# Matmuls of zeros into an open accumulation bank, beside the eight-chunk state scan

## The chip, the cores and the metric

One Trainium2 chip, all 8 NeuronCores, one program for all of them. Two cores share an image: the odd one works on the image turned by 180 degrees, and each stores half of the tokens. The metric is device time in microseconds (us) of the slowest core. Below, PE is TensorE, DVE is VectorE, ACT is ScalarE, POOL is GpSimd, SP is the queue of SyncE.

## The reference

Four layers on four images of 96 channels and 64x64 points. Layer 0 is a windowed selective scan in four directions (windows of 8x8 = 64 points, 192 inner channels, 16 states); layer 1 is a sparse 25x25 convolution on four channels; layers 2 and 3 are linear attention and a feed-forward block in quantised numbers. The change touches layer 0:

```
xz = xh @ in_proj_w                         # xh: layer norm of the window's points
xc = silu(conv3x3(xc) + conv_b)
x_dbl = einsum(xs, x_proj_w)                # xs: four directions; gives ranks, B and C
delta = softplus(dts @ dt_w + dt_b)
h = h * exp(delta * A) + (delta * u) * B    # at each of 64 points of a window
y = einsum(h, C) + D * u                    # summed over the four directions
y = layernorm(y) * silu(z);  out = y @ out_proj_w
```

## The kernel before

**Tiling.** Layer 0 runs in eight chunks of eight windows, T = 512 points on the free axis. A chunk has NS = 32 steps: four directions times eight pairs of states. The 192 channels by two states of a step lie in three tiles of 128 partitions by 512 points. Names are written chunk.step: 3.25 is step 25 of chunk 3.

**A step s, in the main lists of the engines.**
- PE copies the C row of the step onto all partitions (`c_bank`, line 394), adds the weighted states of step s - 3 (LAG = 3) to the open banks `y_a` and `y_b` (line 425: two matmuls into `y_a` every step, two into `y_b` in every second), and copies the B row of step s + 1 (`b_bank`, line 411). The C copy waits for ACT's copy of the C bank before; the B copy waits until DVE has read the B bank of step s.
- DVE multiplies by B (`drive`, line 748, two instructions) and scans (line 761, two instructions), with `decay` from ACT.
- ACT makes the decays of step s + 1 (line 579, three instructions) and copies `c_bank` to `c_all` (line 586).
- POOL weights the states with C (line 852).

**Beside work.** The rest of layer 0 for the next chunk (MEAN and VAR of the layer norm, the 3x3 convolution CONV_A and CONV_B in three parts of three taps each, RANK, PROJ, the gates GATE_A and GATE_B, six units `dt` of delta) and for the chunk before (`post`: JOIN joins the halves of y, 0 and 1 are the norm, 2 the output) is dealt out by the table `STEPS_OF`: each engine does its part behind its main work of that step, in the order of its queue. For PE the table has, among others, ("prep", CONV_A) at steps 1 to 3, JOIN at 3, `post` 0 at 6, GATE_A at 24, GATE_B at 25 and MEAN at 26; for DVE `post` 0 at 6 and MEAN at 26. All of it shares one bank, `work`.

**y_a.** The first add of a chunk (in step 3) opens `y_a`, the last one of a chunk stands in step 2 of the next; ACT reads the bank in between (lines 666 and after, step 2).

After layer 0 the token block (layers 1 to 3) runs; the change leaves it as it is.

Of the kernel before, what the change touches and what calls it, by code (L numbers as in the profile page):

```python
# [1 line left out]

# [5 lines left out]
BF16 = mybir.dt.bfloat16  # L8
# [14 lines left out]
T = NP * L  # L23
# [17 lines left out]
NS = len(STEPS)  # L41
# [4 lines left out]
LAG = 3  # L46
# [24 lines left out]
MEAN, VAR, CONV_A, CONV_B, RANK, PROJ, GATE_A, GATE_B = range(8)  # L71
USES = 8
TAPS_OF = ((0, 1, 2), (3, 4, 5), (6, 7, 8))
# [30 lines left out]
PARTS = {engine: sorted(((step, what, n, part) for (what, n), steps in places.items() for part, step in enumerate(steps) if step is not None),  # L104
                        key=lambda place: place[0]) for engine, places in STEPS_OF.items()}

START = [("prep", 0, n) for n in (MEAN, VAR, CONV_A, CONV_B, RANK, PROJ)] + [("dt", 0, 0), ("dt", 0, 1)] + [
    ("prep", 0, GATE_A), ("prep", 0, GATE_B), ("prep", 1, MEAN), ("prep", 1, VAR)]

# [10 lines left out]
def space_block(nc, d, image, chunks):  # L120

    with ExitStack() as ctx:
        sb = lambda n, s, t=F32: ctx.enter_context(nc.sbuf_tensor(n, s, t))
        ps = lambda n, s: ctx.enter_context(nc.psum_tensor(n, s, F32))
        sem = lambda n: ctx.enter_context(nc.semaphore(n))
# [4 lines left out]
        sel_b = sb("sel_b", [96, N, 128], BF16)  # L130
        gbl = sb("gbl", [C, 2])

        w_aug = sb("w_aug", [C + 1, 2 * DN])
        w_tap = sb("w_tap", [C + 1, 2, 9, 128])
        w_proj_a = sb("w_proj_a", [DA, K, 2, 32])
# [65 lines left out]
        y_a = ps("y_a", [128, T])  # L201
        y_b = ps("y_b", [128, T])
        work = ps("work", [128, T])
# [3 lines left out]
        image_in = [sem(f"image_in{c}") for c in range(0, CHUNKS, LOAD)]  # L207
        stat_step, root_done, acted_done, acted_out = sem("stat_step"), sem("root_done"), sem("acted_done"), sem("acted_out")

        setup_pe, setup_dve, setup_act, setup_pool = sem("setup_pe"), sem("setup_dve"), sem("setup_act"), sem("setup_pool")  # L210
        prep_loaded, post_loaded, stored = sem("prep_loaded"), sem("post_loaded"), sem("stored")
        b_ready, c_ready, y_added = sem("b_ready"), sem("c_ready"), sem("y_added")
# [32 lines left out]
        def at(c, per, n):  # L245

            return c * per + n
# [14 lines left out]
        def run(name, main, work_part):  # L262

            beside = PARTS[name]
            for what, c, n in START:
                for part in range(len(STEPS_OF[name].get((what, n), ()))):
# [107 lines left out]

        @block.tensor
        def _(pe):
            pe.wait_ge(const_first, 16 * NFIRST)
            pe.wait_ge(setup_dve, 5)

# [3 lines left out]
            def main(c, s):  # L383
                if s is None:
                    for r in range(NS - LAG, NS):
                        add(c - 1, r)
                    return
                k, n = STEPS[s]
                if not (c or s):
                    pe.wait_ge(setup_dve, 9)  # L390
                    choose_b(0, 0)
                if s or c:
                    pe.wait_ge(c_copied, at(c, NS, s))
                pe.matmul(c_bank[:, :], sel_b[:, NPAIRS + n, :], rows[:, k, :], start=True, stop=True).then_inc(c_ready, 1)  # L394
                if s >= LAG:
                    add(c, s - LAG)
                elif c:
                    add(c - 1, NS + s - LAG)

                if s + 1 < NS:  # L400
                    choose_b(c, s + 1)
                elif c + 1 < chunks:
                    choose_b(c + 1, 0)

            def choose_b(c, s):
                k, n = STEPS[s]
                if s or c:
                    pe.wait_ge(driven, at(c, NS, s))
                if n == 0:
                    pe.wait_ge(rows_copied[k], at(c, ROWS, ROWS))  # L410
                pe.matmul(b_bank[:, :], sel_b[:, n, :], rows[:, k, :], start=True, stop=True).then_inc(b_ready, 1)  # L411

            def add(c, s):

                k, n = STEPS[s]
                if s == 0 and c:
                    pe.wait_ge(post_act, at(c - 1, QA, EVACUATED_A))
                pe.wait_ge(weighted, at(c, NS, s + 1))

                def fold_into(dst, s, t):  # L420
                    src = hs[:, at(c, NS, s) % STATES, t, :]
                    if STEPS[s][0] % 2:
                        src = src.rearrange("p (w j i) -> p w j i", w=NP, j=PS)
                        dst = dst.rearrange("p (w i j) -> p w j i", w=NP, j=PS)
                    return pe.matmul(dst, fold[:, :], src, start=s < 1 + (t == TILES - 1), stop=t < TILES - 1 and s == NS - 1,  # L425
                                     skip_group_check=True)

                if s == SKIP_A:
                    pe.matmul(y_a[:, :], skip_a[:, :], xs[:, c % 2, 0, :], start=False, stop=False, skip_group_check=True)

                if s == SKIP_B:
                    pe.matmul(y_b[0:DB, :], skip_b[:, :], xs[0:DB, c % 2, 2, :], start=False, stop=False, skip_group_check=True)
                for t in range(TILES - 1):
                    fold_into(y_a[t * DB:(t + 1) * DB, :], s, t)

                if s % 2:
                    if s == 1 and c:
                        pe.wait_ge(post_act, at(c - 1, QA, EVACUATED))
                    for r in (s - 1, s):
                        fold_into(y_b[r % 2 * DB:(r % 2 + 1) * DB, :], r, TILES - 1).then_inc(y_added, 1)  # L440
# [87 lines left out]
            def work_part(what, c, n, part):  # L528
# [4 lines left out]
                else:  # L533
                    post(c, n)

            run("tensor", main, work_part)

        @block.scalar
# [285 lines left out]

        @block.gpsimd
        def _(pool):
            pool.memset(margin, 0.0).then_inc(cleared, 1)
            pool.memset(pad[:, :, :, :], 0.0).then_inc(setup_pool, 1)
            pool.memset(decay[:, :, :, :, :], 0.0).then_inc(setup_pool, 1)
# [653 lines left out]
def program(nc, d, chunks=CHUNKS):  # L1483
    with nc.sbuf_tensor("image", [C, IMG], F32) as image:
        space_block(nc, d, image, chunks)
        token_block(nc, d, image)
# [47 lines left out]
```

## Time and profile before

| | |
|---|---|
| device time, three runs | 1626.41 us median (1626.22 to 1642.85) |
| the profiled execution | 1625.25 us, span of its slowest core (7) 1623.5 us |
| spans of the eight cores | 1615.9 to 1623.5 us |
| mean granted TensorE clock of the cores | 0.789 to 0.798 |
| busy share: DVE, POOL, PE, ACT | 87%, 78%, 75%, 62% |
| chunks 0 to 7 on core 7: first drive to last scan | 81.30 to 1430.90 us |

All times of the trace are of core 7 and count from the start of its span. [...] A chunk between the first and the last takes 170.6 us, from first drive to first drive.

### The profile page before, as it was taken

What the parts mean: (1) busy time and instruction counts of PE and PEld (TensorE: products, weight loads), DVE (VectorE), ACT (ScalarE), POOL (GpSimd) and SP (SyncE); (2) the same over time, 40 slices, a digit from 0 to 9 for tenths busy, and PEclk for the clock granted to TensorE, in tenths of its full rate; (3) what the DMA queues carried; (4) which work ended last, traced back from release to release, by engine and by line L of the source; (5) the groups of instructions that cost most, each with busy time, mean ns of one, the idle gap of its engine ahead of it and who ended that gap; (6) DMA issues with size and microseconds to landing.
All of it is one profiled execution on the core that took longest, in us unless ns stands there. A gap on an engine that the chain in (4) does not pass through costs nothing. (4 is left out here: it accounts for less than half of the span.)

```text
span 1623.5 us, 12406 instructions; the slowest of 8 cores (1615.9 to 1623.5 us)
## 1 busy us (share of the span) xinstructions
PE 1218.7 (75%) x3330; PEld 327.2 (20%) x3330; DVE 1416.4 (87%) x1266; ACT 1006.0 (62%) x1703; POOL 1267.0 (78%) x573
## 2 busy tenths in 40 slices
PE   4677778877877787877877788778877676662986
PEld 1122112211221121211221122112211111110432
DVE  2199999999999999999999999999999999934374
ACT  3476667666566757675766666667676665422583
POOL 3289998989799989988898888998989888631352
PEclk9678768886888678877987788877886876765997
DMA  5212121212112212121121212121212121002000
GB/s 143 57 36 52 31 55 34 52 26 59 35 33 48 46 28 52 26 59 39 29 49 31 67 27 52 32 55 34 52 26 59 34 41 38 1 5 56 1 1 20
DMA packets 28544, 65.72 MB, mean 40 GB/s; under 512 B 7701, under 2 KB 12153, under 8 KB 28346
## 3 DMA queue, kind: packets, MB, share of 16 engines
q1 hardware_dynamic: 28474, 64.93, 17.5%
q8 instruction: 27, 0.44, 0.1%
q14 instruction: 43, 0.35, 0.1%
HBM read 8.81 MB, written 2.55 MB: 7 GB/s over the span
## 5 line engine op out<-in xcount | busy, mean ns | idle before, releaser
L852 POOL TENSOR_TENSOR hs<-hs,c_all 128x1536 f32<-128x1536 f32 x256 | 882.7, 3448 | 160.3 <-DVE hs L761 142.3
L761 DVE TENSOR_TENSOR_SCAN hs<-decay,drive 128x1024 f32<-128x1024 f32 (+1 forms) x512 | 866.6, 1731 | 0.8 <-ACT decay L579 0.8
L579 ACT ACTIVATE decay<-dd,a_neg 128x504 f32<-128x504 f32 x768 | 491.9, 703 | 309.4 <-DVE hs L761 309.0
L748 DVE TENSOR_TENSOR drive<-dd,b_bank 128x1024 f32<-128x1024 f32 (+1 forms) x512 | 461.0, 944 | 16.5 <-PE b_bank L411 16.0
L425 PE MATMUL y_a<-hs,fold 128*64 128x512 f32 x1024 | 356.2, 782 | 4.3 <-POOL hs L852 3.9
L411 PE MATMUL b_bank<-rows,sel_b 96*128 96x512 bf16 x256 | 119.4, 467 | 233.7 <-DVE drive L748 231.2
L425 PE MATMUL y_b<-hs,fold 128*64 128x512 f32 x512 | 186.1, 816 | 0.0
L394 PE MATMUL c_bank<-rows,sel_b 96*128 96x512 bf16 x256 | 117.7, 460 | 68.3 <-ACT c_all L586 65.5
L586 ACT ACTIVATE c_all<-c_bank 128x512 f32<-128x512 f32 x256 | 147.6, 576 | 16.8 <-PE c_bank L394 16.6
L466 PE MATMUL work<-pad,w_tap 97*128 97x512 f32 x270 | 155.2, 722 | 2.9 <-POOL pad L861 2.9
L411 PEld LDWEIGHTS b_bank<-rows,sel_b 96*128 96x128 bf16 x256 | 25.3, 99 | 525.8 <-DVE drive L748 452.9
L425 PEld LDWEIGHTS y_a<-hs,fold 128*64 128x64 f32 x1024 | 58.8, 157 | 119.7 <-issue 106.5
L466 PEld LDWEIGHTS work<-pad,w_tap 97*128 97x128 f32 x270 | 62.1, 231 | 65.3 <-issue 64.1
L425 PEld LDWEIGHTS y_b<-hs,fold 128*64 128x64 f32 x512 | 48.2, 181 | 110.6 <-issue 108.6
L498 PE MATMUL work<-dts,w_dt 32*128 32x512 f32 (+1 forms) x96 | 68.2, 797 | 2.7 <-DVE yln L780 1.5
L394 PEld LDWEIGHTS c_bank<-rows,sel_b 96*128 96x128 bf16 x256 | 25.9, 101 | 213.9 <-ACT c_all L586 144.3
L649 ACT ACTIVATE ex<-work 128x512 f32<-128x512 f32 x48 | 28.4, 592 | 58.8 <-PE work L498 32.8
L898 POOL TENSOR_TENSOR low<-low,ex 128x512 f32<-128x512 f32 x46 | 58.3, 1268 | 1.0
L906 POOL TENSOR_TENSOR stage<-stage,xs 128x512 f32<-128x512 f32 x46 | 58.7, 1275 | 0.0
L903 POOL TENSOR_TENSOR stage<-stage,low 128x512 f32<-128x512 f32 x46 | 58.5, 1272 | 0.0
L900 POOL TENSOR_TENSOR stage<-lg,stage 128x512 f32<-128x512 f32 x46 | 58.4, 1270 | 0.0
L1369 POOL TENSOR_TENSOR xa<-xa,tok_rs 96x512 f32<-96x512 f32 x16 | 20.7, 1297 | 44.3 <-ACT tok_rs L1298 44.3
(182 smaller groups left out, 1121.5 us busy)
## 6 DMA issues: line engine op xcount, KB each, us to landing
dd<-stage SPq DMA_DIRECT2D x192, 256.0 KB, 4.4
rows<-parts SPq DMA_DIRECT2D x96, 32.0 KB, 1.9
image<-in_x SPq DMA_DIRECT2D x4, 384.0 KB, 7.4
act_scratch<-hs SPq DMA_DIRECT2D x1, 1536.0 KB, 7.9
hact<-act_scratch SPq DMA_DIRECT2D x8, 192.0 KB, 2.6
hprep<-act_scratch SPq DMA_DIRECT2D x7, 192.0 KB, 2.4
strips<-field_scratch SPq DMA_DIRECT2D x4, 286.0 KB, 5.3
tokens_out<-tok_out SPq DMA_DIRECT2D x4, 192.0 KB, 2.2
```

The lines of the kernel that those rows point to most:

```text
L394: pe.matmul(c_bank[:, :], sel_b[:, NPAIRS + n, :], rows[:, k, :], start=True, stop=True).then_inc(c_ready, 1)
L411: pe.matmul(b_bank[:, :], sel_b[:, n, :], rows[:, k, :], start=True, stop=True).then_inc(b_ready, 1)
L425: return pe.matmul(dst, fold[:, :], src, start=s < 1 + (t == TILES - 1), stop=t < TILES - 1 and s == NS - 1, skip_group_check=True)
L466: i = pe.matmul(bank[:, :], w_tap[:, t, m, :], pad[:, :, m // 3:m // 3 + PS, m % 3:m % 3 + PS], start=m == 0, stop=m == 8)
L498: pe.matmul(work[:, :], w_dt[ranks, v, :], dts[ranks, :], start=True, stop=True).then_inc(dt_full, 1)
L579: i = act.activation(dst[:, :, lo:hi], src[:, :, lo:hi], ACT.Exp, scale=a_neg[:, k, t, n:n + 1])
L586: act.activation(c_all[:, at(c, NS, s) % CRING, :], c_bank[:, :], ACT.Copy).then_inc(c_copied, 1)
L748: dve.tensor_tensor(drive[:, tiles, :], dd[:, place_no(c, k) % PLACES, tiles, 1, :], b_bank[:, :].rearrange("p (o t) -> p o t", o=1).broad ...
L761: dve.tensor_tensor_scan(dst, dec, drv, 0.0, ALU.mult, ALU.add).then_inc(scan_done, 1)
L852: pool.tensor_tensor(r, r, c_all[:, at(c, NS, s) % CRING, :].rearrange("p (o t) -> p o t", o=1).broadcast_to([128, TILES, T]), ALU.mult).t ...
L903: pool.tensor_tensor(tile[:, 0, :], tile[:, 0, :], low[:, n % 2, :], ALU.add).then_inc(dt_pool, 1)
L906: pool.tensor_tensor(tile[:, 1, :], tile[:, 0, :], xs[:, c % 2, 2 if kind else k % 2, :], ALU.mult).then_inc(dt_pool, 1)
```

## The change

A tile of zeros, `zeros` (128 by 2, BF16), is set by POOL ahead of everything else; PE waits for it once at the start. PE's main work gets one more item: behind the C copy of step s and ahead of the adds it issues `FILL[s - 1]` matmuls of zeros (128 rows, 128 columns, 512 points, BF16) that accumulate into the whole of `y_a`. None is issued in step 3 (the bank is closed), nor in steps 0 to 3 of chunk 0. The list `FILL` is computed when the kernel is built: a step's own work counts 8 passes of 512 columns, beside work by its matmuls, what exceeds 22 passes is carried over to the next step, and a step is filled up to 19. This gives

`FILL = 7 0 0 0 9 7 3 11 7 3 11 0 0 0 11 7 11 11 3 3 7 11 7 11 7 7 7 11 7 11 0 11`

for steps 0 to 31, which is 201 matmuls a chunk and 1,590 in all (7 times 201, and 183 in chunk 0). Each has its own weight load. No other engine's list changes.

```
+OWN, KEEP, ROOM = 8.0, 19, 22
+PASSES = {("prep", RANK): 8, ("prep", PROJ): 8, ("post", 0): 8, ("post", 1): 8, ("post", 2): 12}
+
+def passes(what, n, part):
+    return 4 * len(TAPS_OF[part]) if what == "prep" and n in (CONV_A, CONV_B) else PASSES.get((what, n), 4)
+
+def fills():
+    left, out = 0, []
+    for s in range(NS):
+        work = left + OWN + sum(passes(what, n, part) for step, what, n, part in PARTS["tensor"] if step == s)
+        out.append(max(0, math.ceil(KEEP - work)))
+        left = max(0, work - ROOM)
+    return out
+
+FILL = fills()
...
+        zeros = sb("zeros", [128, 2], BF16)
...
         def _(pe):
+            pe.wait_ge(zeros_set, 1)
...
                 pe.matmul(c_bank[:, :], sel_b[:, NPAIRS + n, :], rows[:, k, :], start=True, stop=True).then_inc(c_ready, 1)
+                if s > LAG or (c and s < LAG):
+                    fill(FILL[s - 1])
                 if s >= LAG:
                     add(c, s - LAG)
...
+            def fill(n):
+
+                nothing = zeros[:, 0:1]
+                for _ in range(n):
+                    pe.matmul(y_a[:, :], nothing.broadcast_to([128, 128]), nothing.broadcast_to([128, T]), start=False, stop=False,
+                              skip_group_check=True)
...
         def _(pool):
+            pool.memset(zeros[:, :], 0.0).then_inc(zeros_set, 1)
             pool.memset(margin, 0.0).then_inc(cleared, 1)
```

PE's queue in steps 24 to 26 of chunk 0 before; `w_aug` are the gates, `mean_c` is MEAN:

```order
L411 MATMUL b_bank<-rows,sel_b 128x512 [waits driven]
L474 MATMUL work<-pad,w_aug 128x512 [waits dt_act]
L394 MATMUL c_bank<-rows,sel_b 128x512 [waits c_copied]
L425 MATMUL y_a<-hs,fold 64x512 [waits weighted]
L425 MATMUL y_a<-hs,fold 64x512
L411 MATMUL b_bank<-rows,sel_b 128x512 [waits driven]
L474 MATMUL work<-pad,w_aug 64x512 [waits prep_act]
L394 MATMUL c_bank<-rows,sel_b 128x512 [waits c_copied]
L425 MATMUL y_a<-hs,fold 64x512 [waits weighted]
L425 MATMUL y_a<-hs,fold 64x512
L425 MATMUL y_b<-hs,fold 64x512 x2
L411 MATMUL b_bank<-rows,sel_b 128x512 [waits driven]
```

The same place now (lines have moved: 394 is 421, 411 is 447, 425 is 461, 474 is 510):

```order
L510 MATMUL work<-pad,w_aug 128x512 [waits dt_act]
L421 MATMUL c_bank<-rows,sel_b 128x512 [waits c_copied]
L438 MATMUL y_a<-zeros 128x512 x7
L461 MATMUL y_a<-hs,fold 64x512 [waits weighted]
L461 MATMUL y_a<-hs,fold 64x512
L447 MATMUL b_bank<-rows,sel_b 128x512 [waits driven]
L510 MATMUL work<-pad,w_aug 64x512 [waits prep_act]
L421 MATMUL c_bank<-rows,sel_b 128x512 [waits c_copied]
L438 MATMUL y_a<-zeros 128x512 x7
L461 MATMUL y_a<-hs,fold 64x512 [waits weighted]
L461 MATMUL y_a<-hs,fold 64x512
L461 MATMUL y_b<-hs,fold 64x512 x2
```

Seven matmuls of zeros now stand between the C copy and the adds, and so ahead of the B copy and of what is beside it (GATE_B, then MEAN, which is the next row behind each piece).

PE's queue from step 1 of chunk 1 on, before; `w_tap` is CONV_A:

```order
L394 MATMUL c_bank<-rows,sel_b 128x512 [waits c_copied]
L425 MATMUL y_a<-hs,fold 64x8x8x8 [waits weighted]
L425 MATMUL y_a<-hs,fold 64x8x8x8
L411 MATMUL b_bank<-rows,sel_b 128x512 [waits driven]
L466 MATMUL work<-pad,w_tap 128x512 [waits prep_pool,setup_pool,dt_act]
L466 MATMUL work<-pad,w_tap 128x512 x2
L394 MATMUL c_bank<-rows,sel_b 128x512 [waits c_copied]
```

and now:

```order
L421 MATMUL c_bank<-rows,sel_b 128x512 [waits c_copied]
L438 MATMUL y_a<-zeros 128x512 x7
L461 MATMUL y_a<-hs,fold 64x8x8x8 [waits weighted]
L461 MATMUL y_a<-hs,fold 64x8x8x8
L447 MATMUL b_bank<-rows,sel_b 128x512 [waits driven]
L502 MATMUL work<-pad,w_tap 128x512 [waits prep_pool,setup_pool,dt_act]
L502 MATMUL work<-pad,w_tap 128x512 x2
L421 MATMUL c_bank<-rows,sel_b 128x512 [waits c_copied]
```

Step 1 has seven matmuls of zeros ahead of the taps (step 0 has eleven); steps 2 to 4, where the other taps and JOIN stand, have none.

## Rows read from the trace of the kernel before

**Rows 1.** The page, the span in 40 slices: VectorE's busy tenths and TensorE's granted clock.

```profile
DVE  2199999999999999999999999999999999934374
PEclk9678768886888678877987788877886876765997
```

**Rows 2.** The waits of VectorE: for whom, total us, times, longest.

```profile
DVE y L786 <- PE work L510: 19.3, 7, 12.5
DVE hprep L766 <- PE work L453: 16.9, 8, 3.4
DVE drive L748 <- PE b_bank L411: 16.0, 8, 3.4
```

**Rows 3.** VectorE in order of time: start, us, operation, idle time before it and its releaser.

```profile
220.53 0.68 DVE L766 TENSOR_TENSOR hprep<-hprep,work 96x512 f32<-96x512 f32 x1 [2.12 <-PE work L453]
282.50 0.69 DVE L786 TENSOR_TENSOR y<-y,work 128x512 f32<-128x512 f32 x1 [1.06 <-PE work L510]
...
431.40 1.83 DVE L748 TENSOR_TENSOR drive<-dd,b_bank 128x1024 f32<-128x1024 f32 x2 [1.87 <-PE b_bank L411]
...
998.04 1.83 DVE L748 TENSOR_TENSOR drive<-dd,b_bank 128x1024 f32<-128x1024 f32 x2 [1.85 <-PE b_bank L411]
1070.83 0.68 DVE L766 TENSOR_TENSOR hprep<-hprep,work 96x512 f32<-96x512 f32 x1 [1.84 <-PE work L453]
1114.14 1.82 DVE L748 TENSOR_TENSOR drive<-dd,b_bank 128x1024 f32<-128x1024 f32 x2 [1.81 <-PE b_bank L411]
...
1302.86 0.69 DVE L786 TENSOR_TENSOR y<-y,work 128x512 f32<-128x512 f32 x1 [1.52 <-PE work L510]
```

**Rows 4.** TensorE in order of time, steps 1 to 4 of chunk 3.

```profile
592.14 5.33 PE L466 MATMUL work<-pad,w_tap 97*128 97x512 f32 x6
...
601.44 0.45 PE L411 MATMUL b_bank<-rows,sel_b 96*128 96x512 bf16 x1
601.72 2.78 PE L466 MATMUL work<-pad,w_tap 97*128 97x512 f32 x6
604.33 0.38 PE L394 MATMUL c_bank<-rows,sel_b 96*128 96x512 bf16 x1
604.64 1.08 PE L425 MATMUL y_a<-hs,fold 128*64 128x512 f32 x4
605.65 0.39 PE L411 MATMUL b_bank<-rows,sel_b 96*128 96x512 bf16 x1
```

**Rows 5.** The same view, steps 4 and 7 of chunk 3.

```profile
610.78 1.03 PE L425 MATMUL y_b<-hs,fold 128*64 128x512 f32 x4
611.74 0.39 PE L411 MATMUL b_bank<-rows,sel_b 96*128 96x512 bf16 x1
...
626.43 0.39 PE L411 MATMUL b_bank<-rows,sel_b 96*128 96x512 bf16 x1 [1.78 <-DVE drive L748]
626.66 0.38 PE L394 MATMUL c_bank<-rows,sel_b 96*128 96x512 bf16 x1
```

**Rows 6.** ScalarE and TensorE in order of time: JOIN, and the C copy of 3.6.

```profile
609.66 0.59 ACT L669 ACTIVATE y<-y_b 64x512 f32<-64x512 f32 x1 [4.25 <-PE y_b L503]
617.18 0.39 PE L394 MATMUL c_bank<-rows,sel_b 96*128 96x512 bf16 x1 [1.69 <-ACT c_all L586]
```

**Rows 7.** All engines in order of time, steps 25 and 26 of chunk 3.

```profile
718.07 0.57 ACT L586 ACTIVATE c_all<-c_bank 128x512 f32<-128x512 f32 x1
718.69 0.61 PE L394 MATMUL c_bank<-rows,sel_b 96*128 96x512 bf16 x1 [3.42 <-ACT c_all L586]
721.14 0.61 PE L411 MATMUL b_bank<-rows,sel_b 96*128 96x512 bf16 x1
721.81 1.80 DVE L748 TENSOR_TENSOR drive<-dd,b_bank 128x1024 f32<-128x1024 f32 x2
722.65 0.57 ACT L586 ACTIVATE c_all<-c_bank 128x512 f32<-128x512 f32 x1
728.01 1.02 PE L453 MATMUL work<-hprep,mean_c 96*96 96x512 f32 x2
729.07 0.68 DVE L766 TENSOR_TENSOR hprep<-hprep,work 96x512 f32<-96x512 f32 x1 [2.16 <-PE work L453]
```

**Rows 8.** A stretch: length, busy us of each engine (x count), clock, DMA share, GB/s.

```profile
717.00:721.00 4.00, 2.31 (x5) 0.40 (x5) 4.00 (x4) 3.94 (x8) 2.66 (x2) 0.58 0.00 0
```

More of the change, by code:

```diff
@@ L1 @@
 from contextlib import ExitStack
+import math
 import numpy as np
@@ L208, in space_block @@
         stat_step, root_done, acted_done, acted_out = sem("stat_step"), sem("root_done"), sem("acted_done"), sem("acted_out")
+        zeros_set = sem("zeros_set")
         setup_pe, setup_dve, setup_act, setup_pool = sem("setup_pe"), sem("setup_dve"), sem("setup_act"), sem("setup_pool")
```

## The prediction

> **What bounds the kernel now.** I read the slices of the page first [rows 1]: from the third slice to the last but six DVE is busy nine tenths or more, while the granted clock of PE wanders between 0.6 and 0.9. Core 7's DVE is the engine that sets chunks 0 to 7, so the change can only be worth what DVE idles there. A plain step is 5.02 us of DVE: the two drives and the two scans follow each other without a gap.
>
> The waits of DVE [rows 2] name PE three times. Part of those totals lies outside the scan: 3.4 us of the drives is the first one of all, 12.5 us of `y` is the last chunk's tail, and 4.5 us of `hprep` lies at the start. In order of time [rows 3] the rest is, on core 7:
> - the drive of step 3 waits 1.81 to 1.98 us in five chunks (2 to 6; first and last are shown), 9.6 us together, and once, in 5.13, 1.85 us;
> - `y` of `post` 0 in step 6 waits 1.04 to 1.52 us in six chunks, 6.8 us;
> - `hprep` of MEAN in step 26 waits 1.84 to 2.18 us in six chunks (0 to 5), 12.4 us; in chunk 6, which has no MEAN, the drive behind the same step waits the 1.2 us that are left of the 16.0.
>
> That is 31.8 us of idle time, 2% of the kernel, and no change of PE alone in the scan can bring more. [...]
>
> **The change part by part.**
>
> *What it adds.* 1,590 matmuls, one pass each. A pass takes 2.61 / 12 = 0.218 us at the high clock (601.72 to 604.33) and (5.33 - 2.78) / 12 = 0.21 us more at the low one, so 0.43 us [rows 4]. No row shows a matmul of zeros; the nearest are B and C copies, BF16 too, with a weight load each, which start 0.23 us apart at the high clock [rows 5]. The bounds for one of them are thus 0.22 us (load hidden) and 0.32 us (the load's 0.10 us not hidden); I take 0.22, since in that row two loads are hidden. A step's passes are (8 x 32 own + 160 beside + 201 zeros) / 32 = 19.3 on average, 4.2 us at the high clock and some 0.2 us of gaps around it, under DVE's 5.02.
>
> *Where they lie.* Eleven of them (2.4 us) in a plain step fit: the C copy starts some 2.5 us before DVE starts its drive, C copy and zeros take 2.6 us, the adds 1.0 or 2.0 us, and the B row may be as late as 5.0 us behind the drive's start before anyone waits. Behind them in PE's queue stand the adds, the B row and the beside work. The adds' readers have room: POOL's states lie in a ring of six.
>
> *Steps 0 to 3.* Eleven zeros in step 0 and seven in step 1 keep PE at work without a pause of more than about 1.2 us, with clock high as in [rows 4] behind dense work. The taps of step 1 then end 2.5 us sooner, and the B row of step 3 starts as soon as DVE has read the bank before it, with 2.8 us to spare. The 9.6 us go, and the 1.85 us of 5.13 as well.
>
> *Step 6.* JOIN's matmul comes some 2 us sooner, since steps 2 to 4 carry no zeros and start earlier; ACT waited 4.25 us for it and ran late from there on, which made PE's C copy of step 6 wait for ACT [rows 6]. ACT's chain moves up by those 2 us; the C copy moves from the drive's start to about 1.4 us before it. Then 1.5 us of zeros, 1.9 of adds, the B row, and 2 us of `post` 0 end at 4.4 us, DVE asks at 5.0. I keep 0.5 us in one chunk (the last, which has no CONV_A to keep PE dense) and count 6.2 us gained.
>
> *Steps 25 and 26.* Here ACT is late for a reason that PE does not change: its `dt` unit waits for POOL. The C copy of 3.25 waits for it until 718.69, with PE idle 3.42 us before, and the clock then stood at 0.58 [rows 7, 8]. The zeros of step 24 are done long before that gap, and seven more stand directly behind the C copy.
>  - If the clock is high in step 25: C copy and zeros 7 x 0.22 + 0.31 = 1.8, `y_a` 1.0, B row 0.39: ready at 721.9 against the 721.81 at which DVE starts now, a wait of 0.1. In step 26 the C copy can start at 723.28 (ACT's copy, 722.65 + 0.57); zeros 1.8, `y_a` 0.91 and `y_b` 0.96 [rows 5], B row 0.25, MEAN 1.02: ready at 728.3. DVE is free at 726.9: it waits 1.35 us where it waited 2.16.
>  - If it is low all through step 25: 2.45 us from C copy to B row as before, plus 7 x 0.43 = 3.0, plus 0.61: 724.75, so DVE waits 2.9 us in a step where it waits for nothing now.
>  - I take a wait of 1.7 us in step 25, between the two: this same gap has the clock down as work resumes (0.58 from 717 to 721), and how soon dense work brings it back is open; the taps of [rows 4] ran 5.3 us at the low level before it rose. Then MEAN is ready 0.7 us after DVE. Together 2.4 us in each of six chunks and 1.7 in chunk 6, 16.1 us, where 12.4 + 1.2 = 13.6 us stand now: a loss of 2.5 us.
>
> *What else moves.* POOL's memset of 128x2 and PE's one wait stand at the start, where PE waits for DMAs and DVE anyway: 0. The tail (last adds, JOIN, norm) has no zeros near it: 0. DVE, ACT and POOL instructions keep their lengths: in the dense steps 12 and 13, DVE's step is 5.02 us as elsewhere.
>
> *The sum.* 9.6 + 1.85 + 6.2 - 2.5 = 15.1 us. The profiled execution has 1625.25 us, which gives 1610.1; the median of the runs is 1.2 us above it: **1611 us**.
>
> [...] The clock's rows show two levels, 0.50 and 1.00, and taps on all eight cores at once leave it at 1.00 (601.5 on). [...]
>
> **The rivals.**
> 1. *The clock stays high through the gap before step 25.* For it: more work just ahead of the gap. Against: the gap itself is untouched and it is the longest in the chunk. The loss of 2.5 turns into 13.6 - (7 x 0.1 + 6 x 1.35 + 0.4) = 4.4 us gained: 9.6 + 1.85 + 6.2 + 4.4 = 22, so 1604 us. 17%.
> 2. *The zeros cost more than a pass, or the low clock reaches further.* With 0.32 us for each, steps 25 and 26 lose 0.7 us more each, 9 us in all, and step 6 keeps part of its wait: 1620 to 1626, nothing gained. For it: no row shows such a matmul. Against: the pair at 0.23 us. 20%.
> 3. [...] 8% together, slower.
>
> **How the numbers follow.** The forecast has 50%, the rivals 17, 20 and 8; 5% is for what I have not thought of, on either side. The likeliest case lies within 1606 to 1616 by itself (a wait of 0.9 to 2.4 us in step 25, and the slowest of eight cores with different clock phases). The range reaches from rival 1 to rival 2: 1601 to 1625. One per cent is 16 us, about what a measurement of this kernel tells from no change, so 1610 is the line, and the forecast stands on it: faster 0.44 (rival 1, half of the forecast), same 0.43, slower 0.13.
>
> **What would show it.** In the profile after: PE's clock above 0.9 in the scan; the drives of step 3 without a wait; no wait of `y` in step 6; but a new wait of drives at step 26 for the B row, 1 to 2.5 us in each chunk, with a lower clock beside it, and `hprep` still waiting 0.5 to 1.4 us. Zeros spaced 0.22 us. The prediction is wrong if zeros are spaced wider, if the clock is low elsewhere, or if 25 shows no new wait.

## The result and the profile after

The changed kernel takes 1618.87 us (median of six runs, 1616.22 to 1623.0) where the kernel before takes 1626.32 us beside it: a ratio of 0.9958, 95% interval 0.9942 to 0.9975, or 7.5 us less. 15 were forecast. In some executions of most versions one die's clock stays lower and the time is longer (1671.96 us in one of e9's six, cores 0 to 3 at 0.829 to 0.843 and cores 4 to 7 at 0.938 to 0.940; up to 1644.68 in the kernel before), so ratios compare the fast runs only, a single run that is named is a fast one, and medians, which are of all runs, lie up to 1.5 us above those of the fast ones. The profiled execution has 1618.73 us, the spans of the cores are 1607.0 to 1616.9 us, and the mean clocks 0.935 to 0.946 (0.789 to 0.798 before).

The page of the changed kernel: the granted clock in 40 slices, and the group of the zeros (count | busy us, mean ns | idle):

```profile
PEclk9689999999999999999999999999999889975997
...
L438 PE MATMUL y_a<-zeros 128*128 128x512 bf16 x1590 | 398.0, 394 | 0.0
```

Against [rows 1], the clock is at nine tenths or more from the fourth slice to the end of the scan, except in two slices at eight. What the change does to PE, it does; the question is what DVE gets of it. The waits of VectorE after, as in [rows 2]:

```profile
DVE yln L816 <- PE work L525: 43.1, 4, 38.3
DVE drive L784 <- PE b_bank L447: 19.3, 8, 3.4
DVE y L822 <- PE work L546: 11.0, 1, 11.0
DVE hprep L802 <- PE work L489: 9.5, 8, 3.4
```

`drive` waits longer than before (19.3 against 16.0) although every drive of step 3 is free now; `y` keeps the tail alone; and `yln` stands in the list with 43.1 - 38.3 = 4.8 us in three more waits. Sorted by step, the idle time of core 7's DVE in the scan is:

| wait for PE in | before | after |
|---|---|---|
| drive of step 3, and of 5.13 | 11.4 | 0 |
| `y` of `post` 0, step 6 | 6.8 | 0 |
| drive of step 26 (B row behind step 25); before, of 6.27 | 1.2 | 15.9, in seven chunks |
| `hprep`, MEAN of step 26 | 12.4 | 4.9, in six chunks |
| `yln`, PROJ of step 19 | 0 | 4.8, in chunks 1, 4, 5 |
| sum | 31.8 | 25.7 |

The wait in the tail went from 12.5 to 11.0 us, and the span of core 7 from 1623.5 to 1616.9.

**Steps 1 to 3.** TensorE in order of time, the changed kernel, the same place as [rows 4]:

```profile
592.06 2.74 PE L502 MATMUL work<-pad,w_tap 97*128 97x512 f32 x6
...
596.85 0.39 PE L447 MATMUL b_bank<-rows,sel_b 96*128 96x512 bf16 x1
597.08 2.78 PE L502 MATMUL work<-pad,w_tap 97*128 97x512 f32 x6
```

The taps of step 1 take 2.74 us instead of 5.33, and the B rows behind them are in time.

**Steps 24 to 26 of chunk 3**, TensorE and then VectorE of the changed kernel; compare [rows 7]:

```profile
715.46 0.61 PE L421 MATMUL c_bank<-rows,sel_b 96*128 96x512 bf16 x1 [3.41 <-ACT c_all L622]
715.87 3.19 PE L438 MATMUL y_a<-zeros 128*128 128x512 bf16 x7
718.99 1.98 PE L461 MATMUL y_a<-hs,fold 128*64 128x512 f32 x4
720.90 0.61 PE L447 MATMUL b_bank<-rows,sel_b 96*128 96x512 bf16 x1
```

```profile
721.54 1.83 DVE L784 TENSOR_TENSOR drive<-dd,b_bank 128x1024 f32<-128x1024 f32 x2 [2.90 <-PE b_bank L447]
...
727.49 0.68 DVE L802 TENSOR_TENSOR hprep<-hprep,work 96x512 f32<-96x512 f32 x1 [0.82 <-PE work L489]
```

The pause of 3.4 us ahead of the C copy is the old one ([rows 7]: 3.42). The zeros stand behind it, so they neither shorten it nor keep the clock up to its end; they run in the low spell behind it (granted clock 0.50 from 715.46 to 720.90), 3.19 us for seven, and the adds (1.98) and the B row (0.61) are in it too. DVE then waits 2.90 us. In chunk 2 the same seven take 2.86 us, but the adds behind them only 1.08 (the clock is 0.56 from 548.03 to 551.22 and 1.00 behind that), and DVE waits 1.44. So it is one thing with two sizes, by where the clock comes back.

**Steps 17 to 19 of chunk 4**, TensorE, a stretch of it (columns as in [rows 8]) and VectorE of the changed kernel:

```profile
840.75 0.44 PE L421 MATMUL c_bank<-rows,sel_b 96*128 96x512 bf16 x1 [1.79 <-ACT c_all L622]
840.98 4.22 PE L438 MATMUL y_a<-zeros 128*128 128x512 bf16 x11
...
846.59 2.57 PE L438 MATMUL y_a<-zeros 128*128 128x512 bf16 x11
...
856.57 1.06 PE L525 MATMUL work<-xs,w_proj_b 64*32 64x512 f32 x8
```

```profile
840.75:844.50 3.75, 3.75 (x10) 1.42 (x11) 3.75 (x4) 2.41 (x4) 3.59 (x3) 0.54 0.00 0
```

```profile
858.38 0.69 DVE L816 TENSOR_TENSOR yln<-work,parts 128x512 f32<-128x512 f32 x1 [1.61 <-PE work L525]
```

This is the wait that was not forecast. PE pauses 1.79 us for ACT's copy, the clock is at 0.54 in the 3.75 us behind, and eleven zeros take 4.22 us instead of 2.57. RANK and PROJ, which run at a clock of 1.00 themselves (from 853.50 to 857.60), come 1.6 us too late for `yln`. In chunk 3 the clock is high behind the same pause (1.80 us), eleven zeros take 2.57 us, and `yln` does not wait.

### The profile page after: what moved, and what is told of

The parts are those of the page before. It is cut to its first block and busy times, and to the rows that moved or that the text cites. A ratio compares the mean times of both kernels' runs of the same rounds, so it can differ in the third digit from the quotient of the medians.

```text
span 1616.9 us, 15587 instructions; the slowest of 8 cores (1607.0 to 1616.9 us)
## 1 busy us (share of the span) xinstructions
PE 1374.2 (85%) x4920; PEld 441.9 (27%) x4920; DVE 1416.4 (88%) x1266; ACT 1005.1 (62%) x1703; POOL 1267.4 (78%) x574
## 5 line engine op out<-in xcount | busy, mean ns | idle before, releaser
L784 DVE TENSOR_TENSOR drive<-dd,b_bank 128x1024 f32<-128x1024 f32 (+1 forms) x512 | 460.3, 942 | 19.3 <-PE b_bank L447 19.3
L438 PE MATMUL y_a<-zeros 128*128 128x512 bf16 x1590 | 398.0, 394 | 0.0
L461 PE MATMUL y_a<-hs,fold 128*64 128x512 f32 x1024 | 284.3, 635 | 4.6 <-POOL hs L889 4.2
L438 PEld LDWEIGHTS y_a<-zeros 128*128 128x128 bf16 x1590 | 162.0, 102 | 183.7 <-issue 23.1
L447 PE MATMUL b_bank<-rows,sel_b 96*128 96x512 bf16 x256 | 102.4, 400 | 75.8 <-DVE drive L784 74.8
L421 PE MATMUL c_bank<-rows,sel_b 96*128 96x512 bf16 x256 | 102.0, 399 | 64.0 <-ACT c_all L622 63.7
L502 PE MATMUL work<-pad,w_tap 97*128 97x512 f32 x270 | 133.2, 633 | 2.9 <-POOL pad L898 2.9
L461 PE MATMUL y_b<-hs,fold 128*64 128x512 f32 x512 | 135.2, 607 | 0.0
L461 PEld LDWEIGHTS y_a<-hs,fold 128*64 128x64 f32 x1024 | 51.7, 137 | 128.3 <-issue 114.1
L502 PEld LDWEIGHTS work<-pad,w_tap 97*128 97x128 f32 x270 | 54.6, 204 | 55.9 <-issue 55.1
L534 PE MATMUL work<-dts,w_dt 32*128 32x512 f32 (+1 forms) x96 | 55.8, 662 | 2.7 <-DVE yln L816 1.5
```

The source lines that it names most:

```text
L438: pe.matmul(y_a[:, :], nothing.broadcast_to([128, 128]), nothing.broadcast_to([128, T]), start=False, stop=False, skip_group_check=True)
L502: i = pe.matmul(bank[:, :], w_tap[:, t, m, :], pad[:, :, m // 3:m // 3 + PS, m % 3:m % 3 + PS], start=m == 0, stop=m == 8)
L784: dve.tensor_tensor(drive[:, tiles, :], dd[:, place_no(c, k) % PLACES, tiles, 1, :], b_bank[:, :].rearrange("p (o t) -> p o t", o=1).broad ...
```

## The experiments

Two places thus ate the gain, the pause before step 25 and the one before step 17. The theory drawn from the trace: zeros that stand behind a long pause of PE cost DVE time, whatever they do for the clock later. In all the diffs `FILL[n]` is the number of zeros in step n + 1.

**e1: the changed kernel without zeros in steps 25 and 26.**

```
+FILL[24] = FILL[25] = 0
```

> The changed kernel without the seven zeros of step 25 and the seven of step 26. Theory A (these zeros, run at the low clock behind TensorE's pause, are the new waits of 1.4 to 2.9 us at the drive of step 26): that wait falls to at most 0.1 us in all seven chunks (15.9 us on core 7), MEAN's wait comes back from 0.8 to between 1.0 and 2.2 us a chunk, so 15.9 - 6 x 0.2 to 1.4 = 8 to 15 us less than the changed kernel, 1604 to 1611 us. Theory B (the low clock alone makes the wait, with or without zeros): drives of step 26 still wait over 1 us, 1617 to 1620 us.

Measured: 1607.76 us, ratio 0.9860 (0.9808 to 0.9911), spans 1601.3 to 1605.9. TensorE and VectorE of core 7, chunk 3:

```profile
710.94 0.61 PE L422 MATMUL c_bank<-rows,sel_b 96*128 96x512 bf16 x1 [3.39 <-ACT c_all L623]
711.48 1.98 PE L462 MATMUL y_a<-hs,fold 128*64 128x512 f32 x4
713.39 0.61 PE L448 MATMUL b_bank<-rows,sel_b 96*128 96x512 bf16 x1
...
720.38 1.04 PE L490 MATMUL work<-hprep,mean_c 96*96 96x512 f32 x2
```

```profile
721.47 0.68 DVE L803 TENSOR_TENSOR hprep<-hprep,work 96x512 f32<-96x512 f32 x1 [2.31 <-PE work L490]
```

The B row is ready before DVE asks, and the seven waits of 15.9 us are gone. MEAN is late again, by 2.2 to 2.4 us in four chunks and 1.0 in one: in chunk 3 the clock is 0.50 from 710.94 to 720.38, all through steps 25 and 26 (adds of 1.98 us). The trade in these two steps is 20.8 us with zeros against 11.5 without, the 1.3 us of the drive of 6.27 included. This is theory A, within its range.

**e2: the same zeros, but ahead of the C copy and of its wait for ACT.**

```
+                if s > LAG or (c and s < LAG):
+                    fill(FILL[s - 1])
                 pe.matmul(c_bank[:, :], sel_b[:, NPAIRS + n, :], rows[:, k, :], start=True, stop=True).then_inc(c_ready, 1)
-                if s > LAG or (c and s < LAG):
-                    fill(FILL[s - 1])
```

> The same zeros, the same number, but ahead of the C copy of their step, where TensorE waits for ScalarE, and not behind it. Theory A (zeros cost where they stand in the queue between a late C copy and the B row, and the pause before that copy lowers the clock): the zeros of step 25 fill half of the 3.4 us pause, the clock mostly stays up, the B row is ready in time; waits of drives at step 26, of PROJ's reader in 19 and of MEAN's reader fall to 0 to 0.5 us each: VectorE idles 1 to 6 us in the scan, 1594 to 1602 us. Theory B (the work of the zeros itself is too much for TensorE, wherever it stands): no faster than the changed kernel, 1615 to 1625 us.

Measured: 1601.62 us, ratio 0.9824 (0.9780 to 0.9868), spans 1592.0 to 1597.9, mean clocks 0.937 to 0.946. TensorE of core 7, steps 25 and 26 of chunk 3:

```profile
701.65 1.69 PE L438 MATMUL y_a<-zeros 128*128 128x512 bf16 x7
705.31 0.39 PE L423 MATMUL c_bank<-rows,sel_b 96*128 96x512 bf16 x1 [1.97 <-ACT c_all L622]
705.63 1.08 PE L461 MATMUL y_a<-hs,fold 128*64 128x512 f32 x4
706.64 0.39 PE L447 MATMUL b_bank<-rows,sel_b 96*128 96x512 bf16 x1
```

The same 1,590 matmuls now run inside the pause. It shrinks from 3.41 to 1.97 us, the clock is high behind it (1.00 from 705.31 to 709.00), and what follows the C copy no longer has seven passes ahead of it. No drive of step 26 waits on any core, and no `yln` in step 19. Idle time of DVE in the scan: 4 to 9 us a core. Most of it is MEAN, 1.0 to 1.1 us where it waits and 2.6 us in one or two chunks of four cores; the rest is drives of step 7 or 13 (0.4 to 0.5 or 2.0 us) on six cores and of 6.27 (0.2 to 1.8 us) on three. Theory A's time held, though MEAN waits longer than the 0.5 us that it gave.

**e3: zeros in steps 0 and 1 alone**, 18 a chunk, 126 in all, placed as in the change.

```
+FILL = [n if s in (NS - 1, 0) else 0 for s, n in enumerate(FILL)]
```

> Only the eleven zeros of step 0 and the seven of step 1 of each chunk, none elsewhere. Theory A (the waits of step 3 are CONV_A at the low clock, which these two steps prevent, and what follows from them in step 6): waits at the drive of step 3 and most of those of y in step 6 are gone (14 to 17 us), those of step 26 are as in the kernel before (12 to 14 us of hprep), 1609 to 1613 us: faster than all 1,590 zeros. Theory B (zeros of all steps are needed to keep the clock up over a chunk's boundary): waits of step 3 stay in half the chunks, 1616 to 1622 us.

Measured: 1605.75 us, ratio 0.9854 (0.9803 to 0.9906), spans 1597.5 to 1604.9, mean clocks 0.817 to 0.822. The waits of VectorE, core 7:

```profile
DVE y L823 <- PE work L547: 15.8, 3, 14.1
DVE hprep L803 <- PE work L490: 10.4, 6, 3.4
DVE drive L785 <- PE b_bank L448: 3.4, 1, 3.4
```

A twelfth of the zeros bring more than twice the gain of all (21.3 us below the kernel before on the same chip). The mean clock barely moves (0.82 for 0.79), yet the drives of step 3 are free, two `y` waits of 0.8 and 0.9 us are left of six, and MEAN waits 5.9 us (10.4 less the 4.5 at the start) instead of 12.4. That half of MEAN's waits goes was in neither theory, and the time is below both ranges. In chunk 2 of this run PE pauses 3.50 us before step 25 as ever, but the C copy of step 26 is at the high clock again (0.39 us, where it takes 0.61 in chunk 3 of the kernel before) and MEAN is in time; the runs don't show why the clock comes back sooner there. The mean clock is not what this kernel lacks.

**e4: the change with data in place of zeros.** `noise` holds 64 values of the image in 96 rows and 0.5 in the other rows; the result of layer 0 is thereby another.

```
-                nothing = zeros[:, 0:1]
+                words = noise[:, :].rearrange("p (o t) -> p o t", o=1)
...
-                    pe.matmul(y_a[:, :], nothing.broadcast_to([128, 128]), nothing.broadcast_to([128, T]), start=False, stop=False,
+                    pe.matmul(y_a[:, :], noise[:, 5:6].broadcast_to([128, 128]), words.broadcast_to([128, 8, 64]), start=False, stop=False,
```

> The changed kernel with the zeros replaced by data (64 values of the first image, repeated along the moving operand, one column of them as weights), so that what is added to y_a is not zero and layer 0's result is not the reference's. Theory A (the clock asks for work, not for what the numbers are): granted clock 0.93 to 0.95 on every core, two levels only, 1616 to 1623 us. [...]

Measured in one run: 1621.45 us, spans 1606.8 to 1619.6. The mean clocks are 0.930 to 0.945. The group of the fills:

```profile
L439 PE MATMUL y_a<-noise 128*128 128x512 bf16 x1590 | 402.9, 399 | 0.0
```

The means are 399 ns against 394, the waits are the same ones (drive of step 26 12.5 to 16.0 us a core, `yln` up to 7.8), and the clock has the same two levels, 0.50 and 1.00, on every core of both traces. The clock of this kernel thus shows no difference between zeros and data.

**e5: zeros ahead as in e2, thirteen in step 25, none in step 26.**

```
+FILL[24], FILL[25] = 13, 0
```

> Zeros ahead of the C copy as in the run before, but thirteen instead of seven in the pause ahead of the C copy of step 25, and none in step 26. Theory A (the pause lowers the clock, and zeros in step 26 delay MEAN): the pause of 3.4 us is filled to 0.5, the clock stays up, and MEAN is ready in time: its waits of 1.0 to 2.7 us go, VectorE idles 1 to 3 us in the scan, 1591 to 1596 us. Theory B (MEAN's wait is ScalarE's lateness alone): its waits stay near 1 us a chunk, 1597 to 1602 us.

Measured: 1602.89 us, ratio 0.9843 (0.9823 to 0.9864), spans 1593.9 to 1598.7: no gain on e2, and just above the range of either theory; MEAN's wait of 1.5 us was in neither. TensorE of core 7, steps 26 and 27 of chunk 3:

```profile
711.13 0.39 PE L424 MATMUL c_bank<-rows,sel_b 96*128 96x512 bf16 x1 [1.83 <-ACT c_all L623]
711.46 1.08 PE L462 MATMUL y_a<-hs,fold 128*64 128x512 f32 x4
712.36 1.80 PE L462 MATMUL y_b<-hs,fold 128*64 128x512 f32 x4
714.10 0.61 PE L448 MATMUL b_bank<-rows,sel_b 96*128 96x512 bf16 x1
714.50 1.72 PE L490 MATMUL work<-hprep,mean_c 96*96 96x512 f32 x2
```

The pause of step 25 is closed, but the one of step 26, which is empty of zeros now, is 1.83 us, and within 1.3 us of work behind it the clock is low (1.00 from 711.13 to 712.30, 0.56 from 712.36 to 716.20): `y_b` 1.80 us, MEAN 1.72. DVE waits 1.52 us for it, here and in three other chunks. The other pause has to be filled too, which e9 does.

**e6: zeros ahead, in steps 0, 1 (11, 7) and 25 (13) alone.**

```
+FILL = [13 if s == 24 else n if s in (NS - 1, 0) else 0 for s, n in enumerate(FILL)]
```

> Zeros ahead of the C copy in steps 0, 1 (11 and 7) and 25 (13) only: 31 a chunk instead of 200. Theory A (only the clock at the taps of steps 1 to 3 and at steps 25 and 26 is worth anything; TensorE has room elsewhere): within 6 us of the version with all of them, 1594 to 1602 us, at a mean clock of 0.82 to 0.86. Theory B (the clock has to be high nearly everywhere): 1604 to 1612 us.

Measured: 1609.02 us, ratio 0.9904 (0.9871 to 0.9937), spans 1602.1 to 1606.2. MEAN waits 1.4 to 1.6 us in four to six chunks and `y` in step 6 waits 0.4 to 0.9 us in five or six, together 10.2 to 12.8 us a core; on two cores a drive of step 13 waits 1.9 us besides. This is theory B's range. It is slower than e3 by the medians (their intervals overlap), so the few zeros of e3 are not simply improved by thirteen at the worst pause. But two things differ from e3: the thirteen, and that the zeros of steps 0 and 1 stand ahead of the C copy here and behind it there. No run separates them, and why `y` waits in more chunks stays open. Against e9 below, which places its 207 a chunk the same way, this run shows what the zeros of the other steps are worth once they stand ahead: 29.7 us below the kernel before on the same chip, where these 31 bring 17.4.

**e7: the change without the eleven zeros of step 17.**

```
+FILL[16] = 0
```

> The changed kernel without the eleven zeros of step 17. Theory A (the wait for PROJ in step 19 is these eleven at the low clock behind TensorE's pause in step 16, handed on through RANK): no wait of yln in step 19 on any core, 1.6 us for each of two or three chunks less, waits of the drive of step 26 as before (1.4 to 2.9 us); span of core 7 near 1612 us. Theory B (PROJ or RANK themselves at the low clock make it): waits of yln of 1 us and more stay in some chunks.

Measured in one run: 1623.77 us, spans 1615.0 to 1621.3. The theory that these eleven are the cause fell: `yln` now waits in all seven chunks, 9.4 us on core 7. TensorE and VectorE, chunk 4:

```profile
846.67 4.90 PE L439 MATMUL y_a<-zeros 128*128 128x512 bf16 x11
```

```profile
860.80 0.69 DVE L817 TENSOR_TENSOR yln<-work,parts 128x512 f32<-128x512 f32 x1 [1.87 <-PE work L526]
```

The pause stands as before, PE is nearly empty behind it, and the low clock comes a step later. There it meets the other fill, the eleven of step 18: the granted clock is 0.51 from 846.67 to 851.57, and they take 4.90 us where they took 2.57. e10 below takes both away.

**e8: the change with fourteen zeros in step 25.**

```
+FILL[24] = 14
```

> The changed kernel with fourteen instead of seven zeros behind the C copy of step 25. Theory A (each zero there lengthens VectorE's wait by a pass, because the B row is queued behind it and has no room left): the wait of the drive of step 26 grows from 1.4 to 2.9 by 7 x 0.22 = 1.5 us at the high clock, up to 3.0 where it is low, to 2.9 to 5 us in each of seven chunks: 10 to 15 us more, 1627 to 1634 us. Theory B (the low clock, not their number, is the price): under 5 us more.

Measured in one run: 1637.68 us, spans 1627.0 to 1635.8, slower than the kernel before. The time is that of core 0, whose clock stands at 0.81 for part of the scan, a level that no other trace shows. Its stretch from 100 to 180 us, and one fill of eleven zeros in it (ten records are kept):

```profile
100.00:180.00 80.00, 76.56 (x234) 23.66 (x238) 76.77 (x62) 52.40 (x90) 71.93 (x33) 0.81 0.17 40
```

```profile
123.51 3.06 PE L439 MATMUL y_a<-zeros 128*128 128x512 bf16 x10
```

These eleven, from 123.51 to the adds at 126.50, are spaced 0.27 us, and six drives of chunk 0 wait 3.9 us for their B rows there. Core 1 has the same; cores 2 to 7 have 0.94 or more in that stretch of their spans. So cores 4 to 7, which take up to 1633.2 us, are the ones to compare, and they lie in theory A's range. TensorE and VectorE of core 7, chunk 3:

```profile
725.37 4.47 PE L439 MATMUL y_a<-zeros 128*128 128x512 bf16 x14
729.77 1.08 PE L462 MATMUL y_a<-hs,fold 128*64 128x512 f32 x4
```

```profile
731.21 1.83 DVE L785 TENSOR_TENSOR drive<-dd,b_bank 128x1024 f32<-128x1024 f32 x2 [3.05 <-PE b_bank L448]
```

On core 7 the wait is 3.0 to 3.3 us in each of the seven chunks, 21.6 us for 15.9. Where the seven zeros had cost 1.4 us it grew by 1.6, the price of seven passes at the high clock (7 x 0.219 = 1.5). Where they had cost 2.9 us it grew by 0.15 only, since the clock is back now before the adds (1.08 for 1.98). The rest of the loss on this core is `yln`, which waits in all seven chunks here (11.2 us for 4.8), the tail (13.6 for 11.0) and 0.9 us in chunk 1. The runs don't show why `yln` waits in more chunks; the pause before step 17 comes later by what step 25 lost in the chunks before.

**e9: zeros ahead, thirteen in step 25 and seven in step 26**, which closes both pauses.

```
+FILL[24] = 13
```

> The zeros ahead of the C copy, thirteen in step 25 (as in the run with 13 and 0) and seven in step 26 (as in the first run with the zeros ahead). The run with 13 and 0 showed MEAN late by 1.5 us because, in step 26, which had no zeros, a pause of 1.83 us let the clock fall, and the adds into y_b took 1.80 us and MEAN 1.72 us. Theory A: each of the two pauses has to be filled, and what is left of MEAN's wait in either run comes from the one that wasn't. Then hprep waits 1.1 us or less wherever it waits, no record of MEAN takes 1.7 us, DVE's idle time in the scan is 3 to 7 us on every core, and the median is 1597 to 1601 us. Theory B: the zeros themselves make PE late there, whatever the clock. Then hprep waits 1.5 us or more in most chunks at the high clock, or the drive of step 26 waits again, idle time 9 us or more, 1602 to 1606 us.

Measured: 1597.59 us, ratio 0.9800 (0.9752 to 0.9847), spans 1590.2 to 1593.7. TensorE of core 7, chunk 3, and the waits of its VectorE:

```profile
701.19 3.01 PE L439 MATMUL y_a<-zeros 128*128 128x512 bf16 x13
704.85 0.39 PE L424 MATMUL c_bank<-rows,sel_b 96*128 96x512 bf16 x1 [0.66 <-ACT c_all L623]
```

```profile
DVE drive L785 <- PE b_bank L448: 6.3, 4, 3.4
DVE hprep L803 <- PE work L490: 4.5, 2, 3.4
```

MEAN waits on no core in the scan; what is left of PE's waits is the drive of step 13 (0.5 or 2.0 us, in one to three chunks), on two cores once that of step 7 (0.5 us). With 0.8 us for ACT at the start of the scan, which every kernel has, that is 2.2 to 3.9 us a core, at or below what theory A gave. Its time held. This is the fastest version, 29.7 us below the kernel before on the same chip. That it beats e2 is shown by the waits (4 to 9 us there) and not by the ratios, whose intervals overlap.

**e10: the change without the zeros of steps 17 and 18.**

```
+FILL[16] = FILL[17] = 0
```

> The changed kernel without the eleven zeros of step 17 and the eleven of step 18. Theory A: RANK and PROJ end late because a fill of zeros that runs at the low clock (4.9 us for eleven) stands ahead of them in PE's queue. With neither fill there the wait of yln in step 19 is gone or under 1 us in all, and the other waits stay as they were (drives of step 26 12 to 16 us, hprep 4.9): profiled run 1610 to 1616 us. Theory B: it is the low clock on RANK, PROJ and the adds themselves that is late, and with fewer zeros the clock is low there more often. Then PROJ's wait is 1 to 2 us in every chunk, 7 to 12 us in all, and the profiled run is 1619 to 1626 us.

Measured in one run: 1611.83 us, spans 1604.6 to 1610.0. `yln` waits in step 19 on no core. TensorE of core 7, steps 18 and 19 of chunk 3:

```profile
673.26 1.98 PE L462 MATMUL y_a<-hs,fold 128*64 128x512 f32 x4
675.02 1.24 PE L462 MATMUL y_b<-hs,fold 128*64 128x512 f32 x4
677.02 0.39 PE L448 MATMUL b_bank<-rows,sel_b 96*128 96x512 bf16 x1 [0.75 <-DVE drive L785]
```

The low spell is still there (adds of 1.98 us, the clock 0.50 from 673.26 to 675.24), and PE still has 0.75 us to spare ahead of RANK. So the wait of step 19 is the product of the two: a low clock and a fill of zeros in it. Neither alone makes it: the fills alone are chunk 3 of the changed kernel, the low clock alone is this run.

## Why the prediction was off

The direction was right and the time lies in the range, but the gain is half of the one forecast.

- *The gains at steps 3, 13 and 6* (9.6 + 1.85 + 6.2): all three came, and 0.6 us more, as `y` in step 6 waits nowhere on core 7. The reason for the first is a low clock in the taps: the granted clock of the kernel before is 0.50 in those of step 1 (592.20 to 597.40) and 1.00 in those of step 2 (601.70 to 604.30), the B row of step 3 stands behind the former [rows 4], and e3 shows that the zeros of steps 0 and 1 bring the gain. For step 6 the forecast path is in the trace too: in chunk 3 PE no longer pauses before its C copy (613.49; 1.69 us before, [rows 6]). But its first norm matmuls also take 1.02 us where they took 1.84 (at a granted clock of 1.00 where it was 0.50), a part that the clock plays and the prediction left out. For 5.13 the prediction gave no reason, and I count it as luck. How much the zeros of the other steps do for both is less clear: e3 has no zeros near them, and there `y` in step 6 waits in two to four chunks a core only, and a drive of step 13 for 1.8 us on four cores; e2 and e9, with zeros, still have drives of step 13 that wait 2.0 us.
- *Zeros at 0.22 us*: right at the high clock (median spacing 0.219 us). But 0.43 us each (0.427 where the clock is 0.50) was the price in just the two places where it counted. The 0.218 us was worked out from a part of three taps, which the list in the kernel counts as twelve passes; twelve spacings of zeros are 2.63 us, and the part took 2.61 [rows 4].
- *The step that failed first: "I take a wait of 1.7 us in step 25, between the two".* The two ends were 0.1 and 2.9 us. On core 7 this wait is 1.4 to 1.6 us in three chunks and 2.8 to 2.9 in four, so at the far end in four of seven: mean 2.27 instead of 1.7, which is 7 x 0.57 = 4.0 us. The argument for the upper end stood in the working: taps at the low level had run 5.3 us before it rose [rows 4]; I split the difference instead. MEAN's wait was 0.82 for 0.7, 0.7 us more. So the term, forecast as a loss of 2.5 us, was one of 20.8 - 13.6 = 7.2.
- *The step that failed second* is a missing one: the count went through the pauses that DVE felt before, and step 17 has a pause of ACT's copy that DVE did not feel. With eleven zeros in its low spell it did: 4.8 us on core 7, 1.6 to 4.8 on the others. The sentence on eleven zeros in a plain step ("fit") took them at 2.4 us.
- *The tail*, held at 0, gained 1.5 us. The prediction had found no zeros near it, but the clock there is not the same. From the last scan to the `y` that waits, the mean clock and the wait are 0.76 and 12.5 us in the kernel before, 0.85 and 11.0 in the changed one, 0.57 and 14.1 in e3, 0.54 and 14.1 in e9, 0.90 and 10.6 in e10 (all core 7), and 1.00 and 9.6 on core 0 of e4; core 0 of e5, with 0.72 and 11.3, is off this line. So the wait goes with the clock as the last chunk ends; no version was made to set that clock by itself.
- *The check of the sum*: 15.1 - (4.0 + 0.7) - 4.8 + 0.6 + 1.5 = 7.7 us, where the profiled executions differ by 1625.25 - 1618.73 = 6.5; 0.4 of the rest is the first drive, which comes at 81.7 instead of 81.3, and 0.8 stays without a name.
- *Rival 1* (the clock stays high through the gap, 1604) did not come by itself: with the zeros of step 24 ahead of the 3.4 us, the C copy of 3.25 still takes 0.61 us. It is what e2 and e9 do by moving the zeros. *Rival 2* was the nearer one in its second half: the low clock did reach further, as the price of zeros behind it. *The third rival*, 8% on the author's estimate, had PE as the bound. It is not: the clock of the profiled execution is 0.50 or 1.00 and mostly the latter (mean 0.935 to 0.946), and DVE idles less for PE than before (25.7 us for 31.8). e4 shows neither a third level nor any difference between zeros and data. A level between, with 0.27 us a pass, was met in the scan of e8 alone, on two cores and for some 100 us; no run here shows what brings it.

## What to carry to other kernels

Work that is there to keep a clock up belongs ahead of the instruction that waits, inside the pause, and sized to it; behind the 3.4 us wait of this kernel it found the clock already down (0.50), cost double (0.43 us a pass for 0.22), and stood in front of all that was late anyway. The mean clock is no goal: 126 zeros at two places (clock 0.82) brought more than 1,590 spread out (0.94), and the same 1,590 one instruction earlier brought 17 us more. That does not make few zeros the best choice: once they stand ahead of the wait, those of the other steps pay as well (e9 against e6). Before fills go into a queue, list every pause of it, also those which nobody waits for yet.

## What the runs showed of the hardware

- The mean granted clock of TensorE, over the eight cores, is 0.935 to 0.946 with 1,590 matmuls of zeros a core (the changed kernel), 0.930 to 0.945 with as many of data in their place (e4), and 0.789 to 0.798 without either (the kernel before).
- Every trace has the levels 0.50 and 1.00. A third one, 0.81, stands in that of e8 alone, on cores 0 and 1 from before 100 us to some 200 us: passes of zeros are spaced 0.27 us there, and the four records of the adds into `y_a` take 1.28 us for 1.08. In the same stretch cores 2 and 3 of that die have 0.96 or more; they stand at 0.81 behind the scan, from 1550 to 1580 us.
- BF16 matmuls of 128x128 by 512 points whose operands are one broadcast value are spaced 0.219 us where the granted clock is 1.00 and 0.427 us where it is 0.50 (medians of the changed kernel, core 7); the weight load of each (0.10 us) runs within that time.
- The low clock did not come at once behind each pause. In e7, where the granted clock is 1.00 from 838.00 to 844.50, the C copy (0.39 us) and the adds (1.08 us) right behind the 1.80 us pause still ran at the high clock, and the B row, which started 2.8 us behind the C copy and after 1.36 us more of waiting, at the low one (0.61 us); behind the pause of 3.4 us the first C copy was already low (0.61 us in chunks 2 and 3 of the changed kernel).
- How long resumed work stayed low differed from chunk to chunk at one place of the changed kernel: the adds that end the fill of step 25 are at 1.08 us in chunk 2, 3.2 us after PE resumed, and at 1.98 us in chunk 3, 3.5 us after it. In e1, without zeros there, PE had work from 710.94 on and its clock was 0.50 until 720.38.
